# Attention inverse transposed by 64 unit columns per level, and a reordered expert middle

### What does this kernel compute?

```python
def step(Sst, inp):                       # attention, one token
    q_t, k_t, v_t, g_t, beta_t = inp
    Sst = Sst * jnp.exp(g_t)[..., None, None]
    kv = jnp.einsum('bhk,bhkv->bhv', k_t, Sst)
    delta = (v_t - kv) * beta_t[..., None]
    Sst = Sst + k_t[..., None] * delta[:, :, None, :]
    return Sst, jnp.einsum('bhk,bhkv->bhv', q_t, Sst)
...
x = layernorm(x + attention(x))
logits = x @ Wr + br                      # experts: E = 12, K = 3, I = 640
top_vals, top_idx = top_k(softmax(logits), K); ew = softmax(top_vals)
for e in range(E):
    sel = top_idx == e
    w_e = sum(where(sel, ew, 0)) / max(sel.sum(), 1)
    h = relu(x @ w1[e] + b1[e]) @ w2[e] + b2[e]
    out = out + sel.any(-1)[..., None] * (w_e * h)
...
x = layernorm(x + out * (1.0 - phi_mask * 0.8))
```

### What was edited?

Two things. In the attention, the turn of a level multiplies X0 not by the 128x128 identity but by the 64 unit columns that belong to the columns the level changed; the product is float32, and ScalarE reads 512 contiguous elements of PSUM instead of every other block of a float16 bank. VectorE makes the unit columns once. In the experts, the loops are unrolled, first(2) goes ahead of the biases and of second(0) (h16 has three buffers instead of two), the gate sums and the gates' turns go between tiles of first(2), and the gates and b2 are split into float16 parts, so that the turns and the bias products are float16.

```diff
@@ attention
+    unit_cols = sb("unit_cols", [P, LEVELS, P // 2], F16)
...
         def turn_level(n, par, lh):
             l, h = lh
             is_free(pe, n, ("p", lh), taking=("turn", lh))
-            out = half16(take(n, "turn", lh))
+            out = take(n, "turn", lh)
             for j in range(8):
-                last = turn(out[:, j], X0[:, 8 * h + j], ident16[:])
+                last = mm(out[:, j * 64:(j + 1) * 64], X0[:, 8 * h + j], unit_cols[:, l], start=True, stop=True)
             filled(last, "turn", lh)
...
-            src = at_bank("turn", lh).bitcast(F16).rearrange("p (q w b) -> p q w b", w=2, b=b)[:, :, 1]
+            src = at_bank("turn", lh).rearrange("p (q b) -> p q b", b=b)
...
             ts(minus16[:], ident, -1.0, None, ALU.mult)
+            for l in range(LEVELS):
+                b = 2 ** (l + 1)
+                nc.vector.tensor_copy(unit_cols[:, l].rearrange("p (q b) -> p q b", b=b),
+                                      ident.rearrange("p (q w b) -> p q w b", w=2, b=b)[:, :, 1])
@@ feed_forward
-    h16 = sb("h16", [P, 2, 2, IT, B * S], F16)
+    h16 = sb("h16", [P, 3, 2, IT, B * S], F16)
...
@@ experts, tensor
+        def gate_sums():
             pe.wait_ge(route, 16)
             mm(bank[:, SUM_BANK, 0:2 * M * E], ones[:], weigh[:].rearrange("p k m e -> p (k m e)"),
                start=True, stop=True).then_inc(route, 1)
-            pe.wait_ge(route, 22)
-            for m in range(M):
-                last = turn(bank[0:E, TURN_BANKS[m // 4], (m % 4) * P:(m % 4 + 1) * P], gate_w[:, :, m], ident)
...
+        def turn_gates():
+            pe.wait_ge(gate_parts, 2)
+            for i in range(2):
+                for m in range(M):
+                    last = turn(bank[0:E, TURN_BANKS[i]].bitcast(F16)[:, m * P:(m + 1) * P], gate16[:, i, m, :], ident16[:])
+            last.then_inc(gT_full, 1)
+
+        def biases():
...
-                    last = mm(o_bank(k)[:, j * H:(j + 1) * H], gT[:, m * P:(m + 1) * P], b2[:],
-                              start=True, stop=True)
+                    for i, (w, g) in enumerate(PARTS):
+                        last = mm(o_bank(k)[:, j * H:(j + 1) * H], gT16[:, g, m * P:(m + 1) * P], b2_16[:, w],
+                                  start=(i == 0), stop=(i == len(PARTS) - 1))
...
-        first(0, 0)
-        first(1, 1)
-        shares()
-        second(0, 0)
-        with pe.Fori(0, (E - 2) // 2) as i:
-            first(i * 2 + 2, 0)
-            second(i * 2 + 1, 1)
-            first(i * 2 + 3, 1)
-            second(i * 2 + 2, 0)
+        first(0, between={IT - 1: second_logits})
+        first(1)
+        first(2, between={4: gate_sums, 8: turn_gates})
+        biases()
+        for n in range(E - 3):
+            second(n)
+            first(n + 3)
+        second(E - 3)
+        second(E - 2)
...
@@ experts, scalar
-        first(0, 0)
-        split2_high(act, 0, 0)
-        first(1, 1)
-        split1_high(act, 2, 0)
-        act.wait_ge(route, 23)
...
+        first(0, between={IT: chances})
+        split2_high(act, 0)
+        split1_high(act, 2)
+        first(1, between={IT - 1: chosen})
+        split2_high(act, 1)
+        split1_high(act, 3)
+        first(2, between={8: gate_rows})
+        for n in range(E - 3):
+            if n + 4 < E:
+                split1_high(act, n + 4)
+            first(n + 3)
+            split2_high(act, n + 2)
```

More of the change, by code:

```diff
@@ L144, in after, with attention @@
     return not isinstance(n, int) or n >= k
-def attention(nc, ins, y_tok, const, ones, bank, sb, sem, experts):
+def attention(nc, ins, y_tok, const, ones, ident16, bank, sb, sem, experts):
     con = sb("con", [P, 2, B * S])
@@ L178, in attention @@
     pT = sb("pT", [P, 2, U, P])
-    ident16 = sb("ident16", [P, P], F16)
     minus16 = sb("minus16", [P, P], F16)
+    unit_cols = sb("unit_cols", [P, LEVELS, P // 2], F16)
     sso = sb("sso", [P, U])
@@ L1099, with feed_forward @@
     gpsimd: Callable
-def feed_forward(nc, ins, y, const, ones, bank, out_dram, sb, sem):
+def feed_forward(nc, ins, y, const, ones, ident16, bank, out_dram, sb, sem):
     w1 = sb("w1", [P, 2, HT, I])
@@ L1112, in feed_forward @@
     b2 = sb("b2", [E, H])
+    b2_16 = sb("b2_16", [E, 2, H], F16)
     wp1 = sb("wp1", [P, HT, HP])
@@ L1142, in feed_forward @@
     tied = sb("tied", [P, M, E, E])
-    gT = sb("gT", [E, B * S])
+    gate16 = sb("gate16", [P, 2, M, E], F16)
+    gT16 = sb("gT16", [E, 2, B * S], F16)
     ident = const[:, 0]
@@ L1151, in feed_forward @@
         "route", "h_full", "h_evac", "o_full", "o_evac", "gcol_ready"))
+    gate_parts, gT_full, gT_evac, b2_parts = map(sem, ("gate_parts", "gT_full", "gT_evac", "b2_parts"))
     summed, mixed, power_made = sem("summed"), sem("mixed"), sem("power_made")
@@ L1189, in rows_of, with load1, load2 @@
         return range(2 * g, 2 * g + 2)
-    def load1(sp, n, par):
-        if not isinstance(n, int) or n > 1:
+    def load1(sp, n):
+        par = n % 2
+        if n > 1:
             sp.wait_ge(w1_low, n - 1)
         sp.dma_start(w1[:, par], ins["w1"].rearrange("e (a p) i -> e p a i", p=P)[n]).then_inc(w1_in[par], 16)
-        if not isinstance(n, int) or n > 1:
+        if n > 1:
             sp.wait_ge(h_evac, (n - 1) * HK)
         sp.dma_start(b1[:, par], ins["b1"][n]).then_inc(w1_in[par], 16)
-    def load2(sp, n, par):
-        if not isinstance(n, int) or n > 1:
+    def load2(sp, n):
+        par = n % 2
+        if n > 1:
             sp.wait_ge(w2_low, n - 1)
@@ L1204, in load @@
     def load(sp):
-        load1(sp, 0, 0)
-        load1(sp, 1, 1)
+        load1(sp, 0)
+        load1(sp, 1)
         sp.dma_start(wr[:], ins["Wr"].rearrange("(a p) e -> p a e", p=P)).then_inc(par_in, 16)
@@ L1214, in load, with split1_high, split2_high, split1_low @@
         sp.dma_start(bp2[:], ins["bp2"].partition_broadcast(P)).then_inc(par_in, 16)
-        load2(sp, 0, 0)
-        load2(sp, 1, 1)
-    def split1_high(act, n, par):
+        load2(sp, 0)
+        load2(sp, 1)
+    def split1_high(act, n):
+        par = n % 2
         act.wait_ge(w1_in[par], 16 * (n - par) + 32)
-        if not isinstance(n, int) or n > 1:
+        if n > 1:
             act.wait_ge(h_full, (n - 1) * HK)
         nc.scalar.activation(w1_16[:, par, 0], w1[:, par], ACT.Copy, scale=SCALE).then_inc(w1_high, 1)
-    def split2_high(act, n, par):
+    def split2_high(act, n):
+        par = n % 2
         act.wait_ge(w2_in[par], 8 * (n - par) + 16)
-        if not isinstance(n, int) or n > 1:
+        if n > 1:
             act.wait_ge(o_full, (n - 1) * OK + 4)
         nc.scalar.activation(w2_16[:, par, 0], w2[:, par], ACT.Copy, scale=SCALE).then_inc(w2_high, 1)
-    def split1_low(dve, n, par):
+    def split1_low(dve, n):
+        par = n % 2
         dve.wait_ge(w1_high, n + 1)
@@ L1234, in split1_low, with split2_low @@
                                        op0=ALU.mult, op1=ALU.subtract).then_inc(w1_low, 1)
-    def split2_low(dve, n, par):
+    def split2_low(dve, n):
+        par = n % 2
         dve.wait_ge(w2_high, n + 1)
@@ L1241, in high_weights @@
     def high_weights(act):
-        split1_high(act, 0, 0)
-        split1_high(act, 1, 1)
+        split1_high(act, 0)
+        split1_high(act, 1)
     def low_weights(dve):
-        split1_low(dve, 0, 0)
-        split1_low(dve, 1, 1)
+        split1_low(dve, 0)
+        split1_low(dve, 1)
     def normalise(dve, g):
@@ L1257, in sync @@
     def sync(sp):
[L1258 to L1269, removed]
+        load1(sp, 2)
+        for n in range(3, E):
+            load1(sp, n)
+            load2(sp, n - 1)
+        load2(sp, E - 1)
         for m in range(M):
@@ L1294, in logits, with first @@
             return last
-        def first(n, par):
+        def first(n, between={}):
             pe.wait_ge(w1_low, n + 1)
             for k, (t, h) in enumerate(FFN_H):
-                if isinstance(n, int) and n == 0 and t == 0:
+                if n == 0 and t == 0:
                     pe.wait_ge(y16_low, 2 * h + 2)
-                if not isinstance(n, int) or n or k >= 2:
+                if n or k >= 2:
                     pe.wait_ge(h_evac, n * HK + k - 1)
@@ L1304, in first @@
                     for i, (w, x) in enumerate(PARTS):
-                        last = mm(h_bank(k), w1_16[:, par, w, a, t * P:(t + 1) * P],
+                        last = mm(h_bank(k), w1_16[:, n % 2, w, a, t * P:(t + 1) * P],
                                   y16[:, x, a, h * S:(h + 1) * S], start=(a == i == 0),
@@ L1308, in first, with second @@
                 last.then_inc(h_full, 1)
-                if isinstance(n, int) and n == 0 and k == IT - 1:
-                    logits(1).then_inc(route, 1)
-        def second(n, par, between={}):
+                if k in between:
+                    between[k]()
+        def second(n, between={}):
             pe.wait_ge(w2_low, n + 1)
@@ L1320, in second @@
                         for i, (h, w) in enumerate(PARTS):
```

(120 more changed lines are left out.)

### Where does the old version spend its time?

One profiled execution on the slowest core, in us unless ns is written; L12 is line 12 of the kernel. 1 busy time (PEld: TensorE's weight loads), 2 busy tenths in 40 slices (PEclk: granted clock), 3 DMA queues, 4 the chain that ended last, 5 costly groups with the idle time before them and its releaser, 6 DMA issues.

```text
span 1531.8 us, 38664 instructions
## 1 busy us (share of the span) xinstructions
PE 1450.4 (95%) x14988; PEld 1170.5 (76%) x14988; DVE 1137.3 (74%) x1982; ACT 1067.1 (70%) x2136; POOL 705.5 (46%) x619
## 2 busy tenths in 40 slices
PE   5689999999999999999999999999978899999996
PEld 3468889898888989898888989888864556656565
DVE  5579999999999998999999898999855432312314
ACT  6577878878787787878778777878655365464640
POOL 0544544545454544555454545545316354353540
PEclk9899999999999999999999999999999899999998
DMA  3000202112020311202021120202231112002100
GB/s 113 1 1 23 57 6 53 30 30 36 23 57 2 57 23 36 36 23 56 2 56 20 39 36 23 46 13 43 36 87 51 35 35 69 34 34 69 34 0 28
DMA packets 100985, 55.70 MB, mean 36 GB/s; under 512 B 74572, under 2 KB 93016, under 8 KB 100824
## 3 DMA queue, kind: packets, MB, share of 16 engines
q1 hardware_dynamic: 100824, 53.47, 14.2%
HBM read 35.62 MB, written 1.05 MB: 24 GB/s over the span
## 4 chain that ended last, share of the span: by engine, by line
PE 72%; issue 12%; POOL 8%; DVE 4%; ACT 2%; DMA 1%; POOLq 0%; SPq 0%; DVEq 0%; ACTq 0%
PE bank L387 11%; POOL h L1623 7%; PE bank L542 6%; PE bank L588 5%; PE bank L485 5%; PE bank L529 5%; PE bank L577 4%; PE bank L559 4%; PE bank L568 3%; PE bank L477 3%; PE bank L469 3%; PE bank L1321 3%; PE bank L437 2%; PE bank L438 2%; PE bank L413 2%
## 5 line engine op out<-in xcount | busy, mean ns | idle before, releaser
L874 DVE SCALAR_TENSOR_TENSOR con<-bank,taps,con 128x1022 f32<-128x1022 f32 (+2 forms) x192 | 245.2, 1277 | 13.1 <-ACT con L657 8.6
L1623 POOL TENSOR_TENSOR h<-h 128x512 f16<-128x512 f32 x120 | 148.1, 1242 | 172.4 <-ACT h L1412 166.6
L1516 DVE SCALAR_TENSOR_TENSOR facc<-bank,gcol,facc 128x256 f32<-128x256 f32 x96 | 42.0, 479 | 220.2 <-PE bank L1321 220.2
L1030 POOL TENSOR_TENSOR gl<-const_sb,gc 128x512 f16<-128x512 f32 x128 | 129.7, 1041 | 152.7 <-DVE gc L884 83.0
L387 PE MATMUL bank<-x,qkv 128*128 128x512 f16 x768 | 182.6, 389 | 10.2 <-DVE con L874 10.1
L1305 PE MATMUL bank<-y,w 128*128 128x512 f16 x720 | 166.6, 381 | 8.0 <-ACT h L1412 5.5
L1411 ACT ACTIVATE h<-bank,b 128x512 f32<-128x512 f32 x120 | 82.4, 687 | 127.2 <-PE bank L1305 125.0
L1321 PE MATMUL bank<-w,h 128*128 128x256 f16 x1440 | 160.8, 274 | 0.0
L1321 PEld LDWEIGHTS bank<-w,h 128*128 128x128 f16 x1440 | 141.6, 98 | 19.9 <-issue 0.7
L932 DVE TENSOR_TENSOR X<-X,bank 128x512 f16<-128x512 f16 x192 | 130.0, 683 | 30.7 <-PE bank L477 29.2
L726 ACT ACTIVATE Z<-bank 128x512 f16<-128x512 f16 x192 | 114.2, 606 | 46.2 <-PE bank L485 44.6
(11 more groups left out here) (211 smaller groups left out, 3885.0 us busy)
## 6 DMA issues: line engine op xcount, KB each, us to landing
w<-in_w SPq DMA_DIRECT2D x24, 640.0 KB, 4.5
w_qkv<-in_W_qkvz SPq DMA_DIRECT2D x16, 512.0 KB, 4.1
w_z<-in_W_qkvz SPq DMA_DIRECT2D x16, 256.0 KB, 2.8
w_out<-in_W_out SPq DMA_DIRECT2D x16, 256.0 KB, 3.0
Z<-in_xT SPq DMA_DIRECT2D x2, 512.0 KB, 5.0
y<-in_x SPq DMA_DIRECT2D x1, 1024.0 KB, 8.1
sqo<-oo SPq DMA_TRANSPOSE x64, 3.1
out_dram<-y SPq DMA_DIRECT2D x8, 128.0 KB, 1.8
```

The costliest lines, as they stand in the source:

```text
L874: stt(out=out, in0=bank[:, 0:B, 0:S - k], scalar=taps[:, par, t, TAPS - 1 - k:TAPS - k], in1=out, op0=ALU.mult, op1=ALU.add).then_inc(tap_ ...
L1030: last = tt(gl[:, g % 2, k].rearrange("p (m r) d -> p m r d", m=2), upper.unsqueeze(1).unsqueeze(1).broadcast_to([P, 2, R, P]), gc[:, par, ...
L1623: tt(h16[:, par, 1, t, at], h32[:, k % H32], h16[:, par, 0, t, at], ALU.subtract)\
```

### How long did it take before?

| | before |
|---|---|
| median of 3 runs | 1535.07 us (1533.1 to 1536.61) |
| profiled execution: its own time / its span | 1533.56 us / 1531.8 us |
| mean granted TensorE clock | 0.982 |
| TensorE (PE) busy | 1450.4 us, 95% |
| VectorE (DVE) busy | 1137.3 us, 74% |
| ScalarE (ACT) busy | 1067.1 us, 70% |
| GpSimd (POOL) busy | 705.5 us, 46% |

### What did the forecast say?

TensorE was taken to bound the attention, busy 99.88 us of 100 in a steady stretch. From 1535 us, 33 us were to go in the attention and 7 us in the expert middle, giving 1495 us, between 1484 and 1510.

### Faster or slower?

Run time went down by 1.6%.

The changed kernel takes 1512.86 us (median of 4 runs, 1507.28 to 1515.1), the kernel before 1535.11 us: a ratio over all runs of 0.9841 with a 95% interval of 0.9828 to 0.9855 (the medians alone give 0.9855). That is 22 us faster; 1495 us, 40 us faster, had been forecast, and the time lies above the range.

A forecast was written before the change was run, and what follows sets the result against it.

The forecast's parts named there:

- A turn of 8 matrices falls from 0.45 to 0.23 us: Attention, TensorE's chain: with 64 moving columns a turn takes the p step's 0.23 us, so each group gives back 0.22 us.
- 192 such groups give 42 us, of which 33 arrive: Attention: 16 heads of 12 groups at 0.22 us each make 42 us, of which 33 us were counted as gain.
- the forecast price: Attention: the saving of 0.22 us that the prediction gave each group's turn.
- The filling costs nothing: Attention, while the pipeline fills: the prediction's sum had no term for a loss there.
- VectorE, at 97%, returns 9 us by its fixed order: Attention: VectorE rises to some 97% busy and TensorE waits for it at places, leaving 33 of the 42 us.
- the allowance: Attention: the 9 us of the 42 us saving that were expected not to arrive, through waits for VectorE.
- first(2) covers the gate waits, and the middle gains 9 us: Expert middle: waits of 2.66 and 1.15 us go, biases and turns shrink, second(0) leaves the low clock; about 9 us.
- Three terms: Expert middle: waits of 2.66 and 1.15 us go, bias products fall from 7.19 to about 5 us, turns from 1.88 to about 1.
- A fourth term: Expert middle: second(0) no longer runs in a stretch whose granted clock is 0.67, worth about 2 us.
- ScalarE's splits cost the middle 2 us: Expert middle: weight splits between three first() in a row, only two banks ahead, cost TensorE some 2 us, leaving 7 us gain.
- Unrolling brings and costs nothing: Experts: unrolling the loops should neither cost nor bring anything, as the attention is unrolled too.

### Why was the prediction wrong?

The direction and the cause were right, the size was not: 40 us were forecast and 22 measured. **The main cause of the gain is the narrower turn of the inverse.** It took 40.5 us of work off TensorE (busy 114.6 to 74.1 us), which bounds the steady heads of the attention; with this edit alone the kernel took 1506.84 us, 0.9816 of the time before, while the rewritten experts alone took 1536.15 us, no gain (ratio 0.9996 to 1.0024). Two steps of the sum failed: all 192 turns were counted as if TensorE bounded each of them, so that the attention was to give 33 us and gave 23.5, and the expert middle was to give 7 us, where the experts as a whole gave nothing. Point by point:

- *A turn of 8 matrices falls from 0.45 to 0.23 us.* Right: the chain after shows 0.23 us. By busy time a turn gave back 0.21 us (40.5 us over 192).
- *192 such groups give 42 us, of which 33 arrive.* This count is the first step that failed. TensorE bounds only the steady heads: there it was busy 67.48 of 67.60 us before, but 58.15 of 65.12 on the way from the second head's gate copy (VectorE's copy of a head's gates) to the third's, while the pipeline fills. With a third of VectorE's convolution work there cut short that way fell from 65.94 to 60.99 us, so TensorE waits for VectorE in it. Thirteen heads, between the third and the sixteenth gate copy, went from 67.6 to 65.4 us at best and gained 25.55 us. The filling and the draining hold 36 of the 192 turns, 7.9 us at the forecast price; the draining gained 1.5 us, the filling lost 3.6.
- *The filling costs nothing.* It was put at nothing, as it was not in the sum. Of the 3.6 us that it lost, 0.8 lie ahead of the first gate copy, where no turn runs; TensorE's first product, which waits for x, started 0.9 us later there. The rest goes with the granted clock, which in 65 to 70 and 70 to 75 us fell from 1.00 to 0.75 and 0.57, means over the two levels of 2.4 and 1.2 GHz, after the turns had become shorter. With the first head's turns done twice, so that as many columns moved as before, the clock was 1.00 again in both, and the way from the first head's gate copy to the third's took 91.95 us instead of 95.33 (92.58 before). The section "What's actually happening" of the Trainium skill's page "TensorE: Matmul & The Clock Gate" says that the clock follows how busy the engine has been; this agrees.
- *VectorE, at 97%, returns 9 us by its fixed order.* Too much. It rose to 95.7%, and with its third convolution tap cut short the thirteen heads took 850.0 us instead of 853.4: it returned 3.4 us. The attention fell short of 42 us by 18.7, twice the allowance: 7.9 us for turns outside the steady heads and 2.0 lost there, 3.4 for VectorE, and 5.4 us, 0.4 a head, that the steady heads did not give even with VectorE relieved. Of this 0.4 the price explains 0.1 (0.21 and not 0.22 us a turn); the rest stays open.
- *first(2) covers the gate waits, and the middle gains 9 us.* Three terms were right or better: waits of 2.66 and 1.15 us became 0.63, the turns 1.06 us instead of 1.88, the biases 3.65 instead of 7.19, where 5 were forecast. For these 48 products were counted; there are 24, and at the forecast's own price of 14.94 us for 120 they make 3.0 us (48 would make 6.0). A fourth term, worth about 2 us, failed: second(0) was to leave the stretch of low clock. It began in one again (0.57 and 0.75 in its first 8 us) and took 16.00 us instead of 14.94, and 14.56 to 14.69 in three other kernels with the same expert code.
- *ScalarE's splits cost the middle 2 us.* The second step that failed. TensorE stalled 4.14 and 2.57 us, and 5.1 us together in each of those three kernels. The place of the splits is the cause: put between tiles, with no stall over 0.85 us, the middle took 69.6 us, where it had taken 75.0 before, 77.1 in the changed kernel's profile and 72.5 to 73.0 in the three. One part is a wait that was not seen: the split of w1 waits for a load it doesn't read, the small bias b1, which counts on the same semaphore and can start only when an earlier expert is evacuated. That wait was 2.10 us in the changed kernel's profile and 0.45 to 0.52 in the three, and it comes back in the steady experts. From its first product to the end the expert part took 367.7 us before, 370.8 in the changed kernel's profile, and 366.0 to 367.1 in the three; with a semaphore of its own for b1 it took 362.5 us, and with the splits spread between tiles 362.9. These two kernels took 1503.33 and 1501.72 us. So the wait costs about 4 us by the common executions and 8 by the profiled one.
- *Unrolling brings and costs nothing.* Not separated. The two halves don't add up: 29.1 us faster and 0.2 us slower by themselves, 22 us faster together. Between the profiles of the narrow turn alone and of both together lie 7.2 us: 3.1 in the experts, 1.5 in the filling, 1.3 in the steady heads and 1.3 in the draining. The first is the long middle of that one execution, and the filling had a lower clock (mean 0.73 instead of 0.80 from the first gate copy to the second). Why the attention, whose code is the same in both, differs by 4 us stays open.

### What carries over to other kernels?

A saving per step is worth its price only in the part where the engine that saves is the bound: count the heads between the filling and the draining, not all of them (156 of 192 turns here). Before work is moved ahead on an in-order engine, look at what each of its waits counts, because a wait that counts a second, late load holds up everything behind it. Read such a wait in more than one execution: 2.10 us in one profile were 0.45 to 0.52 in three others. Where an engine's clock depends on its load, less work in a stretch that it doesn't bound can make that stretch longer: 92.58 us became 95.33 here.

### What did the runs show of the hardware that was not expected?

The distance from the first gate copy to the second was 27.46 us in the kernel before and in that with the experts alone, 27.50 us with the first head's turns twice, and 29.36 to 29.39 us in four kernels with the narrow turn and the new experts; with the narrow turn alone it was 27.97 us. The difference goes with a lower granted clock there (mean 0.84 in the first three, 0.73 to 0.74 in the four, 0.80 with the narrow turn alone), while TensorE's work became less. The attention's code is the same in the last five, so its work alone does not set the clock.

In all six kernels with the rewritten experts second(0) ran its first microseconds at a lowered clock, also with the splits spread between tiles, where TensorE had not stood still for more than 0.85 us at a time since first(1) began. Ahead of it stand the bias products, which use 12 of the 128 rows. Whether they lower the clock was not tried.

TensorE's first product, which waits for the first load of x, started at 5.07 and 5.19 us in the two kernels with looped experts and at 5.65 to 6.37 us in the six with unrolled ones, though the place of the load in the program is the same. Why was not tried.
